# Spectral rows of the expert stage as one f32r product over stacked high and low parts, in place of an fp32 product

## The diff under test

The values of the Green's function are split into an f32r high part and the rest, four rows go to DRAM in place of two, and each image's tile has 35 partitions: high and low values in rows 0 to 3, ones at 4, high values again at 32 and 33, ones at 34. The weights stand to match: high parts in rows 0 to 4, low parts in 32 to 34, zeros between. VectorE rounds each image's 35x256 tile into `g_round` (`round_g`) ahead of its product, which is then f32r. For room in SBUF several buffers move or share space, and the ring of tags has 12 slots in place of 16.

```diff
...
@@ -1038,32 +1038,33 @@
 
     w1h, w1l, w1s = (keep[n][:].rearrange("p (e u) f -> p e (u f)", e=NE) for n in ("w1h", "w1l", "w1s"))
     w2s = keep["w2s"][:].rearrange("p (e u) f d -> p e (u f) d", e=NE)
+    hl = sb("hl", [P, FT, TW], F32R)
     b1 = sb("b1", [P, NE, FT])
     row_of = sb("row_of", [P, NE])
     pick = sb("pick", [P, P], F32R)
-    b2, w_spec = sb("b2", [P, D], F32R), sb("w_spec", [P, D])
+    b2, w_spec = sb("b2", [P, D], F32R), sb("w_spec", [P, D], F32R)
+    SK = 35
+    g_round = sb("g_round", [SK, T], F32R)
     w1 = sb("w1", [P, 2, 3, FF], F32R)
 
-    n_of = sb("n_of", [1, NE])
-    tiles_i, tiles_f = sb("tiles_i", [1, NE], I32), sb("tiles_f", [1, NE])
-    jump = sb("jump", [1, NE])
-    sums = keep["sums"] + [sb("sums3", [1, PAD + NE])]
+    shared = sb("shared", [P, 1136])
+    row = lambda n, k: shared[0:1, n * 64:n * 64 + k]
+    n_of, tiles_f, jump, ex_f, row_f, warm = row(0, NE), row(1, NE), row(2, NE), row(3, NTILE), row(4, NTILE), row(5, 1)
+    tiles_i = sb("tiles_i", [1, NE], I32)
+    sums = keep["sums"] + [row(6, PAD + NE)]
     tile_no = keep["tile_no"]
-    ex_f, row_f = sb("ex_f", [1, NTILE]), sb("row_f", [1, NTILE])
     ex_i, row_i = sb("ex_i", [1, NTILE], I32), sb("row_i", [1, NTILE], I32)
-    warm = sb("warm", [1, 1])
-
-    tag = sb("tag", [P, 16, 2, 2])
+
+    tag = sb("tag", [P, 12, 2, 2])
     x = sb("x", [P, 2, 2, XW])
     xh, xl = sb("xh", [P, 2, TW], F32R), sb("xl", [P, TW], F32R)
     xl1 = sb("xl1", [P, TW], F32R)
     hid = sb("hid", [P, FT, TW])
-    hh, hl = sb("hh", [P, FT, TW], F32R), sb("hl", [P, FT, TW], F32R)
+    hh = sb("hh", [P, FT, TW], F32R)
     y = sb("y", [P, 2, D])
     ones = keep["ones"][:]
 
     lanes, forth, home = slice(EMB, EMB + LANES), slice(EMB, EMB + B), slice(EMB + 32, EMB + LANES)
-    shared = sb("shared", [P, 1136])
     at = [0]
 
     def cut(tile, n):
...
@@ -1089,7 +1090,8 @@
     ratio = wide[lanes, 2 * T:4 * T].rearrange("p (c k s) -> p c k s", c=2, k=SL)
     g_out = wide[forth, 0:2 * T].rearrange("p (c t) -> p c t", c=2)
     v = wide[:, 0:T]
-    raw_b2, scale = hid[:, 0, 0:D], hid[:, 1, 0:D]
+    raw_b2, scale, raw_w = hid[:, 0, 0:D], hid[:, 1, 0:D], hid[:, 2, 0:D]
+    g_high = wide[forth, 2 * T:4 * T].rearrange("p (c t) -> p c t", c=2)
     pot_t = wide[0:NT, 2 * D:2 * D + P]
     gf = wide[:, 2 * T:4 * T].rearrange("p (n t) -> p n t", n=2)
     coef = sb("coef", [P, 4 * SEG])[lanes].rearrange("p (s u c) -> p s u c", s=SEG, u=2)
...
@@ -1102,10 +1104,10 @@
 
     names = """consts count_done table_ready pot_done pot_ready v_out v_in bias_in gelu_loaded b2_high b2_low
         row_of_ready staged picked x_turned x_high x_low hid_done hid_ready hid_high hid_low y_done y_half low_ready
-        y_ready y_out step chain_step chain_done g_out gf_ones spec_w_in spec_w spec_done spec_copied
+        y_ready y_out step chain_step chain_done g_out gf_ones g_rounded spec_w_in spec_w spec_done spec_copied
         added""".split()
     s = {n: sem("f_" + n) for n in names}
-    tag_in = [sem(f"f_tag_in{n}") for n in range(16)]
+    tag_in = [sem(f"f_tag_in{n}") for n in range(12)]
     x_in, g_in, spec_out = ([sem(f"f_{n}{k}") for k in range(2)] for n in ("x_in", "g_in", "spec_out"))
     apart = [shared[:, 0:2 * D], shared[:, 2 * D:4 * D], wide[:, 0:2 * D], space[:, 4 * D:6 * D]]
     y_bufs = [y[:]] + [t.rearrange("p (j d) -> p j d", j=2) for t in apart]
...
@@ -1128,9 +1130,9 @@
             at = sp.value_load(row_i[0:1, i:i + 1], min_val=0, max_val=NE * REGION)
             if i == 0:
                 sp.wait_ge(attention["scattered"], 16 * 4 * B)
-            if i >= 16:
-                sp.wait_ge(s["y_out"], 32 * (i - 15))
-            sp.dma_start(tag[:, i % 16], tbl_dram[bass.ds(at, TW)].rearrange("(j p) c -> p j c", j=2)).then_inc(tag_in[i % 16], 16)
+            if i >= 12:
+                sp.wait_ge(s["y_out"], 32 * (i - 11))
+            sp.dma_start(tag[:, i % 12], tbl_dram[bass.ds(at, TW)].rearrange("(j p) c -> p j c", j=2)).then_inc(tag_in[i % 12], 16)
         sp.wait_ge(s["table_ready"], 2)
         for i in range(2):
             load_tag(i)
...
@@ -1138,8 +1140,8 @@
         for r in (0, 32):
             sp.dma_start(raw_b2[r:r + NE], a["eb2"]).then_inc(s["bias_in"], 16)
         sp.dma_start(scale, a["bk_scale"].broadcast_to([P, D])).then_inc(s["spec_w_in"], 16)
-        for r in range(3):
-            sp.dma_start(w_spec[32 * r:32 * r + 1], a["out_wb"][r:r + 1]).then_inc(s["spec_w_in"], 16)
+        for r, n in ((0, 2), (2, 3), (32, 3)):
+            sp.dma_start(raw_w[r:r + n], a["out_wb"][0:n]).then_inc(s["spec_w_in"], 16)
         for i in range(2, 4):
             load_tag(i)
         sp.wait_ge(s["pot_ready"], 1)
...
@@ -1152,9 +1154,9 @@
 
         def load_g(b):
             if b >= 2:
-                sp.wait_ge(s["spec_done"], b - 1)
-            for c in range(2):
-                sp.dma_start(gf[32 * c:32 * c + 1, b % 2], g_dram[c, b:b + 1]).then_inc(g_in[b % 2], 16)
+                sp.wait_ge(s["g_rounded"], b - 1)
+            for r, n in ((0, 4), (32, 2)):
+                sp.dma_start(gf[r:r + n, b % 2], g_dram[0:n, b]).then_inc(g_in[b % 2], 16)
 
         def store_spec(b):
             sp.wait_ge(s["spec_copied"], b + 1)
...
@@ -1162,8 +1164,9 @@
                          ).then_inc(spec_out[b % 2], 16)
         sp.wait_ge(s["chain_done"], 1)
         for c in range(2):
-            sp.dma_start(g_dram[c], g_out[:, c]).then_inc(s["g_out"], 16)
-        sp.wait_ge(s["g_out"], 32)
+            sp.dma_start(g_dram[c], g_high[:, c]).then_inc(s["g_out"], 16)
+            sp.dma_start(g_dram[2 + c], g_out[:, c]).then_inc(s["g_out"], 16)
+        sp.wait_ge(s["g_out"], 64)
         load_g(0)
         load_g(1)
         for b in range(B):
...
@@ -1177,18 +1180,18 @@
         g = nc.gpsimd
         attention["left"](pool)
         g.memset(hid[:, 0], 0.0).then_inc(s["consts"], 1)
-        g.memset(w_spec[:], 0.0).then_inc(s["consts"], 1)
+        g.memset(raw_w, 0.0).then_inc(s["consts"], 1)
         g.memset(v, 0.0).then_inc(s["consts"], 1)
         g.tensor_tensor(row_of[:], ident[:, 0:NE], ident[:, 32:32 + NE], ALU.add).then_inc(s["row_of_ready"], 1)
-        g.memset(gf, 0.0).then_inc(s["gf_ones"], 1)
+        g.memset(gf[0:SK], 1.0).then_inc(s["gf_ones"], 1)
 
         def gather(i):
-            pool.wait_ge(tag_in[i % 16], 16 * (i // 16 + 1))
+            pool.wait_ge(tag_in[i % 12], 16 * (i // 12 + 1))
             if i >= 2:
                 pool.wait_ge(s["x_turned"], i - 1)
             for j in range(2):
                 pool.indirect_dma_start(out=x[:, i % 2, j], out_offset=None, in_=x2_dram,
-                                        in_offset=bass.IndirectOffsetOnAxis(ap=tag[:, i % 16, j, 0:1].bitcast(U32), axis=0)
+                                        in_offset=bass.IndirectOffsetOnAxis(ap=tag[:, i % 12, j, 0:1].bitcast(U32), axis=0)
                                         ).then_inc(x_in[i % 2], 16)
         for i in range(4):
             gather(i)
...
@@ -1211,7 +1214,7 @@
                 pool.wait_ge(s["y_out"], 32 * i)
             for j in range(2):
                 pool.indirect_dma_start(out=out, in_=y_of(i)[:, j], in_offset=None,
-                                        out_offset=bass.IndirectOffsetOnAxis(ap=tag[:, i % 16, j, 0:1].bitcast(U32), axis=0),
+                                        out_offset=bass.IndirectOffsetOnAxis(ap=tag[:, i % 12, j, 0:1].bitcast(U32), axis=0),
                                         compute_op=ALU.add).then_inc(s["y_out"], 16)
         pool.wait_ge(s["y_out"], 32 * NTILE)
 
...
@@ -1270,11 +1273,11 @@
                 pe.matmul(Y[:, j, 0:D], pick[:], b2[:], start=False, stop=True, skip_group_check=True).then_inc(s["y_done"], 1)
 
         def spectrum(b):
-            pe.wait_ge(g_in[b % 2], 32 * (b // 2 + 1))
+            pe.wait_ge(s["g_rounded"], b + 1)
             if b >= 1:
                 pe.wait_ge(s["spec_copied"], b)
             for j in range(TJ):
-                last = pe.matmul(SPEC[:, j * D:(j + 1) * D], gf[0:EMB + 1, b % 2, j * P:(j + 1) * P], w_spec[0:EMB + 1], start=True, stop=True)
+                last = pe.matmul(SPEC[:, j * D:(j + 1) * D], g_round[0:SK, j * P:(j + 1) * P], w_spec[0:SK], start=True, stop=True)
             last.then_inc(s["spec_done"], 1)
 
         for _ in range(16):
...
@@ -1286,7 +1289,7 @@
         first(1, 1)
         turn(2, 0, 1)
         pe.wait_ge(s["b2_low"], 1)
-        pe.wait_ge(s["spec_w"], 1)
+        pe.wait_ge(s["spec_w"], 3)
         pe.wait_ge(s["pot_ready"], 1)
         second(0)
         with pe.Fori(1, SPEC0 // 2) as m:
...
@@ -1319,7 +1322,7 @@
         act.wait_ge(s["bias_in"], 48)
         act.copy(b2[:], raw_b2).then_inc(s["b2_high"], 1)
         act.wait_ge(s["b2_low"], 1)
-        act.wait_ge(s["spec_w"], 1)
+        act.wait_ge(s["spec_w"], 3)
 
         def emit(i, front, back_):
             if front:
...
@@ -1345,7 +1348,7 @@
```

(28 more changed lines are left out.)

## What the kernel has to compute

```python
v = jnp.clip(x @ v_w + v_b, -V_MAX, V_MAX)
a = (-2.0 + v).astype(jnp.complex64) - 1j
G = bk_green_diag(a)                    # a recurrence forth and back over the 256 tokens
feats = jnp.stack([G.real, G.imag], axis=-1)
...
h = jax.nn.gelu(jnp.einsum('bnd,edf->bnef', x, w1) + b1)
y = jnp.einsum('bnef,efd->bned', h, w2) + b2
ffn_out = jnp.einsum('bne,bned->bnd', comb, y)
feats_c = jnp.clip(feats, -FEAT_CLAMP, FEAT_CLAMP)
spec_out = feats_c @ out_w + out_b      # out_w is (2, 192)
return ffn_out + bk_scale * spec_out
```

## The kernel as it stood

| | us |
|---|---|
| median of three runs (all: 782.84, 783.88, 802.84) | 783.88 |
| the profiled execution, its own time | 781.77 |
| its span | 780.0 |
| TensorE matmul busy | 688.2 (88%) |
| VectorE busy | 500.8 (64%) |
| ScalarE busy | 439.7 (56%) |
| GpSimd busy | 429.6 (55%) |
| spectral products, busy from 595 to 690 us (64 matmuls) | 13.6 |
| TensorE waiting for VectorE's copy of `spec_p` ahead of them (8 times) | 1.7 |
| granted TensorE clock from 490 to 745 us, share of full speed | 1.00 |
| chain that ended last | TensorE up to 704 us, then GpSimd's gathers and scatters and their DMA up to the end |

### One profiled run, no edit

One profiled execution on the slowest core, in us unless ns is written; L12 is line 12 of the kernel. 1 busy time (PEld: TensorE's weight loads), 2 busy tenths in 40 slices (PEclk: granted clock), 3 DMA queues, 4 the chain that ended last, 5 costly groups with the idle time before them and its releaser, 6 DMA issues.

```text
span 780.0 us, 17218 instructions
## 1 busy us (share of the span) xinstructions
PE 688.2 (88%) x4992; PEld 640.2 (82%) x4993; DVE 500.8 (64%) x1474; ACT 439.7 (56%) x852; POOL 429.6 (55%) x452
## 2 busy tenths in 40 slices
PE   3568889999999999899973799999999999999980
PEld 2338669989989888898872699999999999999980
DVE  1444336777777776577644389889998655676730
ACT  1334356666666666466601277777777656667750
POOL 7772223355555444444424457777777655576754
PEclk9559979999999999799965799999999999999995
DMA  8962401211111111111000233343433444746322
GB/s 205 232 151 87 127 26 52 63 51 49 49 49 49 49 49 49 49 49 39 25 25 25 58 50 60 60 65 54 67 57 64 74 90 93 156 87 120 58 32 30
DMA packets 63729, 55.08 MB, mean 71 GB/s; under 512 B 24345, under 2 KB 55536, under 8 KB 63680
## 3 DMA queue, kind: packets, MB, share of 16 engines
q0 software_dynamic: 19744, 23.48, 18.0%
q1 hardware_dynamic: 43936, 31.03, 15.4%
HBM read 32.52 MB, written 25.10 MB: 74 GB/s over the span
## 4 chain that ended last, share of the span: by engine, by line
PE 47%; POOL 10%; DMA 10%; issue 9%; DVE 8%; ACT 3%; DVEq 1%; POOLq 0%; SPq 0%; ACTq 0%
PE e_yp L1264 7%; PE a_ab L622 5%; DMA tbl_dram<-entry,slot 5%; PE e_yp L1265 3%; PE e_hidden L1245 3%; POOL tbl_dram L555 3%; PE e_hidden L1250 3%; PE e_hidden L1251 3%; PE e_hidden L1246 3%; PE e_hidden L1247 3%; PE a_fa L629 3%; POOL result L1213 2%; POOL a_split L533 2%; PE e_xt L1232 2%; PE e_spec_p L1277 2%
## 5 line engine op out<-in xcount | busy, mean ns | idle before, releaser
L1264 PE MATMUL e_yp<-x_w2s,e_hh 128*128 x468 | 140.9, 369 | 2.0 <-DVE e_shared L1575 2.0
L1213 POOL DMA_INDIRECT result<-e_y,e_tag x56 | 96.7, 1726 | 55.9 <-DVE e_y L1575 40.8
L1566 DVE TENSOR_TENSOR e_hl<-e_hid,e_hh 128x512 fp32r<-128x512 f32 x117 | 79.9, 692 | 65.0 <-ACT e_hh L1341 64.7
L1333 ACT ACTIVATE e_hid<-e_hidden,e_b 128x256 f32<-128x256 f32 x234 | 103.9, 475 | 28.1 <-PE e_hidden L1251 12.9
L1265 PE MATMUL e_yp<-x_w2s,e_hl 128*128 x468 | 118.1, 252 | 0.0
L622 PEld LDWEIGHTS a_ab<-a_values,a_masked 128*128 128x128 f32 x768 | 101.1, 203 | 13.5 <-issue 12.8
L622 PE MATMUL a_ab<-a_values,a_masked 128*128 (+1 forms) x768 | 106.4, 284 | 4.6 <-DVE a_masked L883 4.6
L1341 ACT CAST e_hh<-e_hid 128x512 fp32r<-128x512 f32 x117 | 72.4, 621 | 66.4 <-PE e_yp L1265 66.4
L1190 POOL DMA_INDIRECT e_x<-x_dram,e_tag x78 | 84.4, 1083 | 39.9 <-issue 20.3
L1264 PEld LDWEIGHTS e_yp<-x_w2s,e_hh 128*128 128x128 f32 x468 | 88.9, 190 | 2.2 <-issue 2.2
L1265 PEld LDWEIGHTS e_yp<-x_w2s,e_hl 128*128 128x128 f32 x468 | 90.5, 193 | 0.0
(11 more groups left out here) (261 smaller groups left out, 1651.4 us busy)
## 6 DMA issues: line engine op xcount, KB each, us to landing
a_raw<-in_ew SPq DMA_DIRECT2D x16, 288.0 KB
x_w2s<-in_ew SPq DMA_DIRECT2D x8, 384.0 KB, 11.3
x_w2s<-in_ew SPq DMA_DIRECT2D x16, 192.0 KB, 12.4
h_dram<-x_w2s SPq DMA_DIRECT2D x8, 384.0 KB, 2.7
a_hb<-h_dram SPq DMA_DIRECT2D x16, 192.0 KB, 2.4
result<-a_hb SPq DMA_DIRECT2D x16, 192.0 KB, 2.0
x_dram<-a_att SPq DMA_DIRECT2D x16, 192.0 KB, 2.1
spec_dram<-e_space SPq DMA_DIRECT2D x16, 192.0 KB, 2.2
```

The lines of the kernel that those rows point to most:

```text
L1213: pool.indirect_dma_start(out=out, in_=y_of(i)[:, j], in_offset=None, out_offset=bass.IndirectOffsetOnAxis(ap=tag[:, i % 16, j, 0:1].bitca ...
L1264: pe.matmul(Y[:, j, 0:2 * D], hh[:, f, c], w(f, 2 * D), start=f == 0, stop=False, skip_group_check=True)
L1333: act.activation(hid[:, f], HID[:, f % 4, f // 4], ACT.Gelu_apprx_tanh, bias=b1[:, bass.ds(e, 1), f]).then_inc(s["hid_ready"], 1)
```

## On the chip

Run time went up by 2.8%.

The changed kernel took 810.0 us (median of ten runs, 799.62 to 822.32) against 783.36 us of the kernel before (median of ten, 780.68 to 806.29). The ratio is 1.028, with a 95% interval of 1.0231 to 1.033.

The account below looks back on a forecast made before the run. TensorE was taken to set the pace in the expert stage, with GpSimd's scatters setting the end from 704 us. From 783.9 us, -5 (products) +9 (pause) +1 (clock) gave 789 us, range 781 to 795.

Parts of the forecast that it names:

- TensorE sets the pace: Expert stage: TensorE bounds it, a tile turning in 7.7 us, or 9.4 us where it carries two spectral products.
- the order of SyncE's queue makes a pause: Ahead of the first spectral product: a tag load waiting for tile 20 holds the Green's function's stores to about 617 us.
- Lost once: At the first spectral product, 623 us for 613.86 us: VectorE and TensorE both stand still, 9 us lost a single time.
- The clock after the pause: Behind the pause ahead of the first spectral product: a lower clock may take 1 us more.
- The gain of the product: Eight tiles with spectral products: f32r saves 0.65 us a tile, 5 us in all; 8 us if given back in full.
- the pair of f32r products: Spectral products on TensorE: a pair over 192 columns takes 0.22 us, where four fp32 passes take 0.65 to 0.89 us.
- The sum: Whole kernel: 783.9 - 5 + 9 + 1 = 789 us.
- only shifted: From 704 us on: GpSimd's scatters set the end and only shift.
- The way to a slower time that the prediction named: Clock low for a whole tile, then rounding copies delay every tile: about 801 us; chance 0.07 of over 2% slower.

## Afterwards

### Why the prediction was wrong

**The main cause.** The time rose, from 783.36 to 810.0 us, because the ring of tags (the row numbers of each tile of tokens) shrank from 16 to 12 slots, not because of the product. With 16 slots put back into the changed kernel it took 785.13 us (ratio 1.0019, interval 0.9961 to 1.0077); with 12 slots in the kernel before, and nothing else changed, 809.35 us (ratio 1.035, interval 1.0233 to 1.0468), against 1.028 for the whole change. Each tag load reuses a slot and so waits for the scatter of the tile 12 back. SyncE works in program order, and twice such a load stands ahead of a transfer that TensorE needs soon: TensorE waited 9.3 us and 7.0 us.

**That TensorE sets the pace and that the order of SyncE's queue makes a pause: right.** The first spectral product was forecast for 623 us in place of 613.86 us, a wait of 9 us. It came at 621.09 us, in a run that stood 2.1 us earlier at this tile, and TensorE waited 9.3 us. VectorE stood still with it, 10.8 us at the rounding copy. The Trainium skill, "TensorE: Matmul & The Clock Gate", in the section "Architectural detail: the array is 16× 32×32, not 1× 128×128", has VectorE's queue as strict FIFO (first in, first out); the trace agrees, as the weight copies that stand behind the rounding copy in the program left at 621.50 us, after it.

**"Lost once": wrong, and this is the step that failed.** The prediction had one pause, of 9 us, as it read only the tag loads ahead of the first stores of the Green's function. The tag load of tile 38 sits further down the same queue, ahead of the load of image 14's rows, and with 12 slots it waits for tile 26's scatter. That scatter is the one that GpSimd holds back for the add of the first spectral half, which lands at 686.5 us. The load left at 692.43 us for 668.99 us before, and TensorE waited 7.0 us for the fifteenth product: 8.8 us for the tile, with the lower clock behind it (0.57 from 695.0 to 700.6 us). With the tag loads of tiles 30 to 32 moved behind the stores, which takes only the first wait out of the changed kernel, the eight tiles with spectral products took 83.1 us for 94.8 us in the profiled run, and this pause stayed: its tile was 9.6 us longer than before the change. The timed runs of that kernel, 802.13 us in the median, do not show the gain by themselves.

**The clock after the pause: right in kind, too small.** One microsecond was allowed for a lower clock behind the one pause. From 621 to 627 us the granted clock was 0.50, the 1.2 GHz level, and a pair of output products took 0.53 us for 0.285 us at 2.4 GHz. Some 11 pairs went by before it rose at about 628 us; the tile was longer by 2.8 us beyond the wait (12.1 - 9.3). The clock had been 1.00 up to the pause; the engine had then done nothing for 9.3 us.

```profile
621.00:624.00 3.00, 2.75 (x9) 0.50 0.01 2
624.00:627.00 3.00, 3.00 (x13) 0.50 0.00 0
627.00:628.70 1.70, 1.70 (x10) 0.66 0.35 118
628.70:633.00 4.30, 4.30 (x36) 1.00 0.14 48
```

These are windows of the changed kernel's TensorE: stretch, length, busy time (instructions), granted clock, DMA share, GB/s.

**The gain of the product: right in kind, 5 us forecast, under 2 us measured.** An undisturbed tile went from 9.41 to 9.18 us, 0.23 us in place of the 0.65 us forecast. The rounding copy took 0.28 us, where 0.3 us had been put down for it. The term mis-sized was the pair of f32r products, put at 0.22 us after a pair over 128 rows. Over 35 rows a pair took 0.40 us, or 0.46 us behind the wait for the copy, and the product behind the first pair 0.38 us in place of 0.20 us. With the same product over all 128 rows, the added ones meeting zero weights, the pair took 0.20 us and the one behind it 0.20 us, and a tile 8.78 us: 0.63 us gained, near the forecast, though over the eight tiles that kernel was no faster than the one with 35 rows (73.9 us both). The Trainium skill, "TensorEngine Tiling (Array Packing)", section "Key Properties", says that a change of tiling mode drains TensorE, and its section "When to Use Tiling" puts row tiling at a contraction of at most 64. The trace is in line with such a rule: the 35-row weight load starts at 642.41 us, 0.07 us before the turn ahead of it ends, with TensorE's weight side idle 0.17 us before it, while the 65-row load of the kernel before starts 0.28 us before its turn ends, with no idle time. That the mode is the cause, no run here shows by itself.

**The sum.** Forecast: -5 + 9 + 1 = +5 us. In the profiled runs, from tile 23's turn (TensorE's transposition of its rows) to tile 31's, which enclose the eight tiles with spectral products: +12.1 us for the tile of the first pause, +8.8 us for that of the second, -1.3 us for the six between, together +19.6 us, and 1.0 us from there to the end, which the prediction had as only shifted. The span grew by 18.6 us, as the changed kernel's run stood 2.1 us earlier at tile 23's turn. The way to a slower time that the prediction named, a clock low for a whole tile and rounding copies that hold up every tile, is not what happened: the clock was low for some 7 us behind the first pause, and with 16 slots put back the rounding copies held TensorE up by 0.3 us a tile.

### What to carry to other kernels

When a ring of buffers is shortened to make room, list every refill in the queue's program order, name the consumer that each now waits for, and look at what stands behind it in that queue; do it to the end of the queue, for the slowest consumer above all, not only for the first one found. Transfers that a busy engine needs soon belong ahead of refills that may wait. And a price read from products of one shape is not the price of another: here fewer rows made the product dearer, and its neighbour too.

### What the runs showed that was not expected

- The 35-row f32r product costs more than the 128-row one: 0.40 us a pair for 0.20 us, and 0.18 us at the product behind it, at the same granted clock of 1.00 (one trace with 128 rows).
- Loads of a few rows seem to be held up beside an accumulating DMA. In the 16-slot kernel with 128 rows, this piece of the chain is the load of one image's rows while the add of the spectral half runs (9.64 us, where such a load took 1.24 and 1.70 us in the chain of the changed kernel). In the 16-slot kernel with 35 rows the load for the same image left at 667.68 us, and VectorE waited for it until 676.77 us. Whether the add holds it, or the store of spectral rows (192 KB) that leaves just before it on SyncE's queue, was not tried:

```profile
669.34 0.86 SPq L1160
670.23 9.64 DMA e_wide<-g_dram
680.24 0.47 PE e_spec_p L1281 x2
```

- The stretch ahead of the expert stage, which the expert code does not touch, ended between 434.7 and 443.0 us in the six profiled runs, a spread of 8 us, nearly as large as one of the pauses. Its cause stays open.
